# A two-layer graph network kernel: how the source numbers are loaded, how the node blocks are ordered, and the padding tile

## The edit

The source numbers are loaded in three transfers (96 rows, one row, and the 336 left over) instead of two (97 rows and the 336). In the first iteration of the edge softmax the second layernorm is done after the first scan and difference, on VectorE and ScalarE. The last iteration of the first hop's gather, of the second hop's gather and of its scatter has 7 tiles instead of 8; the tile left out is set to zero once. The last five node blocks (16, 8, 8, 8, 8 rows wide, the last two on 106 partitions) become three of 16 (on 128, 122 and 112 partitions). In the node stage SyncE issues the ag_tab load of block m ahead of the node loads of block m+2, and stores block m-1 in the same round instead of m-2; VectorE normalises block m+2 instead of m+1 before the adds of block m, and ScalarE does that block's deviation after the relu of block m.

```diff
-for parts, k in ((P, NK // 2), (P, NK // 4), (P, NK // 4), (106, NK // 4), (106, NK // 4)):
+for parts, k in ((P, NK // 2), (122, NK // 2), (112, NK // 2)):
...
+def real_tiles(i):
+
+    return range(T - 1 if i == NI - 1 else T)
+
+
+def landed(i):
+
+    return 16 * sum(len(real_tiles(k)) for k in range(i % RING, i + 1, RING))
...
-                sp.dma_start(srcn[0:full, :], src[0:full * CHUNK].rearrange("(c e) -> c e", e=CHUNK)).then_inc(s_loaded, 16)
+                sp.dma_start(srcn[0:full - 1, :], src[0:(full - 1) * CHUNK].rearrange("(c e) -> c e", e=CHUNK)).then_inc(s_loaded, 16)
+                sp.dma_start(srcn[full - 1:full, :], src[(full - 1) * CHUNK:full * CHUNK].rearrange("(c e) -> c e", c=1)).then_inc(s_loaded, 16)
...
 # edge softmax, ScalarE: from the head of round 0 to behind weights(0)
+                    if g == 0:
+                        layernorm_squares(nc, act, ls, 2, cc[:, :, :], sq[:, :, :])
+                        layernorm_rstd(nc, act, ls, 2, epsc, vs[:, :], lnv[:, :], rs[:, :])
...
 # edge softmax, VectorE: from ahead of max_scan(0) to behind difference(0)
+                    if g == 0:
+                        for name in ("sum", "cent", "sqsum"):
+                            norm(1, name)
...
 # first hop's gather, second hop's gather and scatter
-                    for t in range(T):
+                    for t in real_tiles(i):
...
 # node stage, SyncE
                 for m in range(NT):
+                    load_edges(m)
                     if m + S - 1 < NT:
                         load_nodes(m + S - 1)
-                    load_edges(m)
-                    if m >= 2:
-                        store(m - 2)
-                store(NT - 2)
+                    if m >= 1:
+                        store(m - 1)
                 store(NT - 1)
...
 # node stage, ScalarE
+                deviation(0)
+                deviation(1)
                 for m in range(NT):
                     mean_in(m)
                     rows_out(m)
-                    if m + 1 < NT:
-                        layernorm_rstd(nc, act, ls, m + 2, epsc, vs[:, 0:wide(m + 1)], lnv[:, 0:wide(m + 1)], rs[:, 0:wide(m + 1)])
                     relu(m)
+                    if m + 2 < NT:
+                        deviation(m + 2)
...
 # node stage, VectorE
                 normed(0)
+                normed(1)
                 for m in range(NT):
-                    if m + 1 < NT:
-                        normed(m + 1)
+                    if m + 2 < NT:
+                        normed(m + 2)
                     add(m)
```

More of the change, by code:

```diff
@@ L25 @@
 NC = EP // CHUNK
+assert EP - E >= P
 NTL = EP // P
@@ L174, in _ @@
                 act.wait_ge(filled, 2)
-                act.wait_ge(s_loaded, 16 * 2)
+                act.wait_ge(s_loaded, 16 * 3)
                 act.dma_start(dstn[0:1, 1:CHUNK + 2], dst[0:CHUNK + 1].rearrange("(c e) -> c e", c=1)).then_inc(d_loaded, 16)
@@ L216, in _ @@
                 nc.vector.tensor_copy(sel[:, :].rearrange("k (i o) -> k i o", o=F), spread(ident[0:F, 0:F], F)).then_inc(v_sel, 1)
-                dve.wait_ge(s_loaded, 16 * 2)
+                dve.wait_ge(s_loaded, 16 * 3)
                 nc.vector.tensor_copy(srcf[:, :], srcn[:, :]).then_inc(v_srcf, 1)
@@ L504, in _ @@
                     i, u = g // U, g % U
-                    if g == 0:
-                        layernorm_squares(nc, act, ls, 2, cc[:, :, :], sq[:, :, :])
                     if 0 <= g - 2 < NG:
@@ L514, in _ @@
                         copy_hb(g + 1)
-                    if u == 0 and i + 1 < NI:
+                    if u == 0 and 0 < i and i + 1 < NI:
                         layernorm_rstd(nc, act, ls, i + 2, epsc, vs[:, :], lnv[:, :], rs[:, :])
@@ L704, in _ @@
                         carry(g)
[L705 to L708, removed]
+                    if here[1] and g > 0:
                         norm(at, here[1])
@@ L787, in _ @@
                     if i >= RING:
-                        pool.wait_ge(g_full[i % RING], 16 * T * (i // RING))
+                        pool.wait_ge(g_full[i % RING], landed(i - RING))
                     pool.sem_inc(pool_gate, 1)
-                    for t in range(T):
+                    for t in real_tiles(i):
                         k = i * T + t
@@ L844, in _ @@
                 nc.vector.memset(acc[:, :, :], 0.0).then_inc(cleared, 1)
+                nc.vector.memset(g_all[:, NTL - 1, :], 0.0)
+                nc.vector.memset(stage_all[:, NTL - 1, EK:LK], 0.0)
                 nc.vector.memset(stage_all[:, :, F:EK], 1.0).then_inc(cleared, 1)
@@ L872, in norm @@
                 def norm(i):
-                    dve.wait_ge(g_full[i % RING], 16 * T * (i // RING + 1))
+                    dve.wait_ge(g_full[i % RING], landed(i))
                     if i > 0:
@@ L1059, in in_place @@
                 def in_place(i):
-                    pool.wait_ge(sent[i % RING], 16 * T * (i // RING + 1))
+                    pool.wait_ge(sent[i % RING], landed(i))
                     pool.sem_inc(placed, 1)
@@ L1108, in relu, with deviation @@
                         act.activation(n_hid[:, cols], n_ph[:, cols], ACT.Relu, bias=b1c[:, :]).then_inc(n_hid_done, 1)
-                layernorm_rstd(nc, act, ls, 1, epsc, vs[:, :], lnv[:, :], rs[:, :])
+                def deviation(m):
+                    layernorm_rstd(nc, act, ls, m + 1, epsc, vs[:, 0:wide(m)], lnv[:, 0:wide(m)], rs[:, 0:wide(m)])
+                deviation(0)
+                deviation(1)
                 for m in range(NT):
@@ L1120, in forth @@
                 def forth(i):
-                    pe.wait_ge(g_full[i % RING], 16 * T * (i // RING + 1))
+                    pe.wait_ge(g_full[i % RING], landed(i))
                     if i > 0:
```

## What the kernel has to compute

```python
def reference(x, src, dst, edge_attr_16, ...):
    h = jnp.maximum(_layernorm(x, axis=-1), 0.0)
    x = x + _L0_gnn_ref(h, edge_attr_16, L0_gnn_W_msg, L0_gnn_b_msg, L0_gnn_W_attn, L0_gnn_b_attn, src, dst)
    h = jnp.maximum(_layernorm(x, axis=-1), 0.0)
    x = x + _L1_gnn_ref(h, edge_index, L1_gnn_W1_l, L1_gnn_b1, L1_gnn_W1_r, L1_gnn_W2_l, L1_gnn_b2, L1_gnn_W2_r)
    return x

# _L0_gnn_ref, for every edge and each of 16x16 products
w_m = (efeat @ W_msg + b_msg).reshape(E, 16, 16); w_a = (efeat @ W_attn + b_attn).reshape(E, 16, 16)
e1, e2 = w_m * feat[src][:, :, None], w_a * feat[src][:, :, None]
attn = softmax of e2 over the edges of one dst
ft = segment_sum(e1 * attn, dst); return ft.sum(axis=1)

# _L1_gnn_ref, twice: 16 -> 32 with relu, then 32 -> 16
agg = segment_sum(x[src], dst) / max(deg, 1)
out = agg @ W_l + b + x @ W_r
```

## The kernel as it stood

| what | value |
|---|---|
| time, median of 3 runs | 2833.88 us (2833.55 to 2836.92) |
| the profiled execution: its time, its span | 2834.92 us, 2833.1 us |
| busy share of the span: PE, DVE, ACT, POOL | 65%, 62%, 35%, 75% |
| stage 90 to 1290 us: DVE, POOL busy | 1170 of 1200, 946 of 1200 |
| stage 2310 to 2770 us: PE, DVE, ACT, POOL busy | 196, 117, 76, 352 of 460 |
| stage 2770 to 2833 us: PE, DVE, ACT, POOL busy | 27, 13, 11, 15 of 63 |

### One profiled run, no edit

The page is one execution under the profiler, slowest core; times in us unless marked ns, Lnnn a source line. Parts: engine busy times, 40 slices in busy tenths (PEclk is TensorE's granted clock), DMA queues, the critical chain, the costliest instruction groups (busy, mean ns, idle before and its releaser), DMA issues. The chain is left out here.

```text
span 2833.1 us, 24253 instructions
## 1 busy us (share of the span) xinstructions
PE 1845.1 (65%) x6020; PEld 1036.2 (37%) x6020; DVE 1762.6 (62%) x2485; ACT 1003.9 (35%) x2124; POOL 2130.2 (75%) x2141
## 2 busy tenths in 40 slices
PE   4999999999999999962222222466656634434344
PEld 1554554555455455541111121233333323222222
DVE  5999999999999999975555444222222222222222
ACT  3667676766767676640000000000000001111111
POOL 6788888888888888657777777677777777777773
PEclk9999999999999999999999999855565555555555
DMA  5321111111111111101111112100101012222221
GB/s 181 95 79 49 32 31 31 31 31 31 24 31 31 31 31 31 29 4 20 21 20 20 21 21 21 30 14 13 14 13 14 14 35 77 70 88 77 72 74 47
DMA packets 194026, 113.25 MB, mean 40 GB/s; under 512 B 137893, under 2 KB 171562, under 8 KB 192866
## 3 DMA queue, kind: packets, MB, share of 16 engines
q1 hardware_dynamic: 130078, 91.68, 11.8%
q0 software_dynamic: 62720, 19.79, 6.3%
q10 hardware_dynamic: 1092, 0.24, 0.0%
HBM read 72.02 MB, written 39.52 MB: 39 GB/s over the span
## 5 line engine op out<-in xcount | busy, mean ns | idle before, releaser
L1068 POOL DMA_INDIRECT ag_tab<-ag_all,row_t x392 | 387.4, 988 | 119.5 <-issue 118.3
L792 POOL DMA_INDIRECT g_all<-f_tab,src_t x392 | 380.7, 971 | 119.8 <-issue 119.8
L1055 POOL DMA_INDIRECT stage_all<-a_tab,g_all x392 | 369.9, 944 | 133.6 <-issue 119.2
L413 POOL DMA_INDIRECT f_tab<-f_all,row_t x392 | 391.8, 1000 | 96.1 <-issue 92.8
L398 POOL DMA_INDIRECT x_all<-in_x,src_t x384 | 370.5, 965 | 120.2 <-issue 100.9
L550 PE MATMUL p_e<-rows,wts 17*128 17x512 f32 x392 | 402.9, 1129 | 31.7 <-ACT al L474 31.7
L545 PE MATMUL p_hb<-rows,wts 16*128 16x512 f32 x392 | 404.4, 1133 | 9.6 <-issue 3.1
L554 PE MATMUL p_wm<-rows,wts 17*128 17x512 f32 x392 | 401.4, 1125 | 2.4 <-DVE e L612 2.4
L565 PEld LDWEIGHTS p_f<-out_sum,ratio 128*128 128x128 f32 x1568 | 341.8, 330 | 152.4 <-issue 152.4
L565 PE MATMUL p_f<-out_sum,ratio 128*128 128x16 f32 x1568 | 352.2, 375 | 7.9 <-ACT f_all L493 7.9
L1205 DVE TENSOR_TENSOR_SCAN h_acc<-h_keep,h_acc,h_two 16x1024 f32<-16x1024 f32 x49 | 114.3, 2334 | 318.9 <-PE h_two L1138 318.9
(11 more groups left out here) (129 smaller groups left out, 3183.0 us busy)
## 6 DMA issues: line engine op xcount, KB each, us to landing
mask_b<-mask_d SPq DMA_DIRECT2D x49, 512.0 KB, 3.8
ag_tab<-zeros SPq DMA_DIRECT2D x8, 1568.0 KB, 8.0
x_all<-ag_tab SPq DMA_DIRECT2D x23, 512.0 KB, 4.2
f_tab<-none_rows SPq DMA_DIRECT2D x8, 833.0 KB
x_all<-in_x,src_t POOLq DMA_INDIRECT x392, 2.4
f_tab<-f_all,row_t POOLq DMA_INDIRECT x392, 2.2
g_all<-f_tab,src_t POOLq DMA_INDIRECT x392, 2.4
stage_all<-a_tab,g_all POOLq DMA_INDIRECT x392, 2.4
```

The lines of the kernel that those rows point to most:

```text
L413: pool.indirect_dma_start(f_tab, bass.IndirectOffsetOnAxis(ap=row_t[:, k:k + 1], axis=0), f_all[:, k, :], None) \
L792: pool.indirect_dma_start(g_all[:, k, :], None, f_tab[0:N, :], bass.IndirectOffsetOnAxis(ap=src_t[:, k:k + 1], axis=0)) \
L1055: pool.indirect_dma_start(stage_all[:, k, F:LK], None, a_tab, bass.IndirectOffsetOnAxis(ap=g_all[:, k, F:XW].bitcast(i32), axis=0)) \
L1068: pool.indirect_dma_start(ag_tab, bass.IndirectOffsetOnAxis(ap=row_t[:, k:k + 1], axis=0), ag_all[:, k, :], None) \
```

## A guess before measuring

Time was set by the source wait, GpSimd's indirect transfers in the hops and what follows the last scatter; savings of 6.5 + 3.9 + 19, some 29 to 30 us, gave 2804 us, between 2796 and 2813.

## On the chip

Run time went down by 1.0%.

The changed kernel takes 2804.78 us (median of 4 runs, 2804.63 to 2805.04), the kernel before 2835.32 us on the same chip (median of 4, 2833.55 to 2836.92): 30.5 us less, ratio 0.9897 with a 95% interval of 0.9885 to 0.9909. The profiled execution took 2804.65 us with a span of 2802.9 us, 30.2 us under the 2833.1 us of before.

What follows compares the result with a forecast made beforehand.

Steps and rivals of the forecast that it cites:

- Start: Wait for the sources at the start: in at about 5 us instead of 11.72, 6.5 us less, everything behind moving along.
- First iteration of the edge softmax: Reordered first iteration of the edge softmax: claimed to be worth 1 us either way.
- Padding tiles: GpSimd's stream in the hops: three fewer tiles at 1.29 us each, 3.9 us; last scatter ends near 2780 us.
- End: Behind the last scatter: landing 2, load and block 11, another block about 7, store 4; about 24 us instead of 42.9.
- Why the end shrinks: Node blocks at the end: before, every block's ag_tab load is issued only when the block before is finished.
- The large blocks: 23 large node blocks: the scatter paces their cycle (20.7 us), so the new order gives nothing but the last one's lag.
- The way to a slower kernel: Node stage, three buffers: a 22 us loop would put blocks over 30 us behind, about 2845 us; chance of slower 0.02.

## Afterwards

### Why the prediction was right, and where it missed

The forecast was 2804 us by a sum of 6.5 us at the start, 3.9 us for three padding tiles and 19 us behind the last scatter; 2804.78 us was measured. The main cause of the gain is the wait behind the last scatter: 42.85 us of the span lay there before and 26.5 us after, 16.3 of the 30.2 us. The second is the source load, 7.3 us. In the profile the three terms came to 7.3, 6.5 and 16.3 us, 30.2 in all against a forecast of 29.4. So the sum is nearer than its terms: 0.8 us too little at the start and 2.6 in the hops were made up for by 2.7 us too much at the end, and that is luck. One step was also wrong in its reason.

- **Start.** Priced at 6.5 us from the 97-row load (10.3 us from issue to use) and the 96-row load of dst (2.5 us). The use of the sources came 7.75 us earlier, the edge softmax started 8.25 us earlier, and 7.3 us of it were left where the first hop starts. With the 97-row load put back alone the kernel took 2815.28 us and gained 8.8 us less over the kernel before. The extra issue cost next to nothing, where the forecast had allowed about 1 us.
- **First iteration of the edge softmax.** Its second layernorm was moved behind the first scan, which was held to be worth 1 us either way. The scan comes earlier, but VectorE waits the longer for gathered rows; with the old place of the layernorm back the first hop started at 1272.6 us instead of 1272.7.
- **Padding tiles.** Priced at 1.29 us each. In the profile a tile is 1.25 to 1.27 us, 3.8 us for three. The hops gave 6.5 us in all. Of the rest, some 1.6 are the scatter stage, whose mean transfer was 984 ns instead of 988 and which differs by more than that between executions, 0.7 the passage from the first hop to the second, and 0.4 the first hop's gathers. So the term was right for what it named, and the sum was helped by something that it didn't.
- **End.** It was said that 24 us would stay behind the last scatter: 2 for its landing, 11 for a load and a block, 7 for another block, 4 for the store. 26.5 stayed. What failed is the load of the block of 122 partitions, which was costed like one of 128. It took 7.6 us from issue to use, where the forecast's 11 us hold 3.0 for it (the block of 16 before, 2790.17 to 2793.14), and TensorE stood still for 6.2 us. The block behind it took 7.6 us to its adds and the next one 6.8, as forecast. The passage from the scatter's end to that load was 1.2 us and that from the start of the last adds to the end of the span 3.2, and these two lower prices hid 1.6 us of the 4.6 that the load cost more. With that load issued as 112 and 10 rows, 21.3 us stayed, and the kernel took 2802.40 us and gained 34.5 us over the one before instead of 30.5. The evidence lay in the forecast itself: it had priced a 97-row load against a 96-row one, and didn't ask the same of 122.
- **Why the end shrinks.** The forecast said that before, every block's ag_tab load is issued only when the block before is finished. It isn't so for the last two blocks, whose loads have no node loads ahead of them: in the kernel before they were issued at 2814.30 and 2815.08 us, right behind the one at 2812.83. So the old order holds back three of the five old last blocks and one of the three new ones, and the order of issue and the number of last blocks are in part two ways to the same saving. From the 42.85 us behind the scatter, the new order alone (with the five old last blocks) saved 10.6 us, three blocks alone (with the old order) 11.5, and both 16.3, not 22. 5.2 us of the missing part are the wait for the 122-partition rows: with that load split, both save 21.5 us. How much the two overlap isn't shown by this, as each of the single kernels has slow loads of its own: the one with the old order waited for the 122 rows too, if only 1.8 us, and the one with the five old blocks for loads of 106 rows, which took 4.1 to 5.0 us. Some 1.7 us with the old order may besides be TensorE's clock, which was 0.50 there ahead of the adds of the last block of 32 and 1.00 in the changed kernel.
- **The large blocks.** The forecast said that the new order gives nothing in the 23 large blocks, since the scatter paces their cycle. It was right. In the kernel before, SyncE's waits from 2300 to 2770 us were mostly for a block's adds, and in the changed kernel they are for the scatter (who waited, for whom, us, times, longest). Before:

```profile
SPq L1008 <- DVE n_o L1231: 353.2, 22, 17.9
SPq L1021 <- POOLq L1061: 70.6, 14, 19.1
```

After:

```profile
SPq L1036 <- POOLq L1075: 414.4, 24, 28.8
SPq L1023 <- DVE n_o L1249: 13.3, 3, 4.9
```

The 24 waits for placed rows are one for each of the 23 large blocks and the first block of 16: the node stage now keeps up and waits for GpSimd at every block. Before, it had such a wait at 14 of them only.

- **The way to a slower kernel.** It was that normalising two ahead, with three buffers, ties the adds of a block to loads issued only after the adds before. The loop exists, but it was seen to bind only in small blocks: in the changed kernel with the five old last blocks, adds of a block of 8 waited 3.8 us beyond TensorE for it (2780.53 to 2784.37), where the node rows awaited were 106 and took 4.8 us against 2.2 for 128. In the large blocks it fits into the 20 us that the scatter takes for two iterations. And normalising ahead wasn't needed for the end: with one block ahead 26.2 us stayed behind the scatter.

What stays open is 5 to 6 us in the scatter stage: the changed kernel with normalising one block ahead put back took 2811.46 us, though what lay behind its scatter was unchanged; its scatter stage took 509 us where that of the changed kernel took 503.7, and the eight profiled executions ranged from 501 to 509 us.

### What to carry to other kernels

Where a producer paces a long stage, count what must follow its last item, and find for each late block which instruction ahead of it in the issuing queue really waits; the savings of two changes that cut the same wait need not add up. Look at the row count of every transfer whose landing is waited for: a load of 97 or 122 rows took three to four times as long as one of 96 or 128, and issuing such a load as a multiple of 16 rows and a rest cost a few tenths of a us for the further issue. An instruction moved ahead of a wait brings nothing when the next wait is on the same slow supplier.

### What the runs showed of the hardware

- A load of 97 rows of 2 KB ran at 26 GB/s on a share of 0.07 of the 16 DMA engines, one of 122 rows at 47 GB/s on a share of 0.13; a load of 96 rows was in use 2.5 us after its issue, and 122 rows issued as 112 and 10 after 2.4 us instead of 7.6. Loads of 106 rows (53 to 106 KB) were in use 4.1 to 5.0 us after their issue, at 47 GB/s on a share of 0.14.
- The stage of GpSimd's 391 scatters differed between profiled executions by up to 8 us (501 to 509 us), with mean transfers of 978 to 998 ns, so a difference of a few us between two kernels that share this stage can't be read from one execution of each.
- TensorE's 16 matmuls of a block's last step took 2.00 us at a granted clock of 1.00 and 3.67 us at 0.50.
